# Constant matmuls in the waits at the stage seams, and four of eight inverse row sums spread by DMA

## The edit

`keep_busy` issues matmuls of constant weights (128x128 by 128x512, 16 bit) into a PSUM bank whose contents are not yet in use. It is called at the seams of the stages: 4 in a projection that has a predecessor's sums to finish, 7 and 3 at the start of each attention, 6 and 4 around the first sums in the second layer, and 9 ahead of that layer's second score pass. In the projection, the predecessor's last sums are moved ahead of the terms that need the low part of x. Chunks 2 to 5 of the inverse row sums are no longer spread by matmuls: eight DMAs with a broadcast source put them into four SBUF buffers, and `normalise` reads those.

```diff
+BY_DMA = [2, 3, 4, 5]
+BY_PE = [c for c in range(NC) if c not in BY_DMA]
+BUFFERS = range(4)
...
+        def keep_busy(bank, times):
+            for _ in range(times):
+                nc.tensor.matmul(bank, wq[0][:, 0, 0:128], wq[0][:, 0, 0:CH], start=True, stop=True)
...                                          # projection, unit(c, k)
                         if n == 0:
                             pe.wait_ge(s_xh, c + 1)
+                        if n == 2 and c == 0 and k == 0 and between:
+                            between(pe)
                         if n == 2:
                             pe.wait_ge(s_xl, c + 1)
...
+                if between:
+                    keep_busy(slot(5), 4)
                 for c in range(NC):
                     unit(c, 0)
-                    if c == 0 and between:
-                        between(pe)
                     unit(c, 1)
                     value_unit(c)
...                                          # attention
                 if free:
                     pe.wait_ge(*free)
+                keep_busy(both, 7)
                 pe.wait_ge(s_ev, NC - 1)
                 pe.wait_ge(s_ve, NC - 1)
                 scores(0, 0)
+                keep_busy(both, 3)
                 pe.wait_ge(s_ev, NC)
...                                          # second layer
+            Rb = [junk[:, k, :].rearrange("p (g n) -> p g n", n=CH) for k in range(2)] + [z, res]
...
                 broadcast(0)
                 if between:
+                    keep_busy(slot(0), 6)
                     between(pe)
+                    keep_busy(slot(0), 4)
                 for c in range(NC):
-                    if c + 1 < NC:
+                    if c + 1 in BY_PE:
                         broadcast(c + 1)
                     for t in range(CT):
                         project(c, t)
...
+                pe.wait_ge(s_free, len(SIDES))
+                keep_busy(psL, 9)
                 pe.wait_ge(s_row, 16)
...                                          # normalise, on VectorE
-                    dve.wait_ge(s_bc, c + 1)
-                    nc.vector.tensor_tensor(O[:, :, cs], O[:, :, cs],
-                                            spread_to(c).rearrange("p (g n) -> p g n", n=CH), ALU.mult
-                                            ).then_inc(s_norm, 1)
+                    if c in BY_PE:
+                        dve.wait_ge(s_bc, BY_PE.index(c) + 1)
+                        inverse = spread_to(c).rearrange("p (g n) -> p g n", n=CH)
+                    else:
+                        turn, k = divmod(BY_DMA.index(c), len(BUFFERS))
+                        dve.wait_ge(s_rb[k], 16 * NG * (turn + 1))
+                        inverse = Rb[k]
+                    nc.vector.tensor_tensor(O[:, :, cs], O[:, :, cs], inverse, ALU.mult).then_inc(s_norm, 1)
...
+            def spread_rows(sp, dram, n):
+                c, k = BY_DMA[n], n % len(BUFFERS)
+                cs = slice(c * CH, (c + 1) * CH)
+                for g in range(NG):
+                    sp.dma_start(Rb[k][:, g, :], r_dram[dram, g * G:(g + 1) * G, cs].unsqueeze(1)
+                                 .broadcast_to([G, D, CH])).then_inc(s_rb[k], 16)
...                                          # sync of the second layer
+                if b is not None:
+                    sp.wait_ge(behind.signals["l_free"], NC)
+                for n in BUFFERS:
+                    spread_rows(sp, dram, n)
                 sp.wait_ge(s_rec, 1)
```

More of the change, by code:

```diff
@@ L632, in second_layer @@
             s_bc = sem(root, "s_bc")
+            s_rb = [sem(root, f"s_rb{k}") for k in BUFFERS]
             s_norm = sem(root, "s_norm")
@@ L718, in broadcast @@
                     if c:
-                        pe.wait_ge(s_norm, c)
+                        pe.wait_ge(s_norm, BY_PE[BY_PE.index(c) - 1] + 1)
                     if c == 1 and between:
@@ L1123, in sync @@
                 rows(2)
+                for n in range(len(BUFFERS), len(BY_DMA)):
+                    sp.wait_ge(s_norm, BY_DMA[n - len(BUFFERS)] + 1)
+                    spread_rows(sp, dram, n)
                 sp.dma_start(ww_sb, ww.rearrange("(t p) o -> p t o", p=128)).then_inc(s_ww, 16)
@@ L1151, in second_layer @@
                     s_pa, s_pb, s_side, s_free, s_gp, s_gh, s_s0, s_mx, s_m16, s_mb, s_e0, s_n, s_tr, s_t, s_row, s_r1,
-                    s_s, s_e, s_h, s_l, s_y, s_yf, s_res, s_st] + s_rc
+                    s_s, s_e, s_h, s_l, s_y, s_yf, s_res, s_st] + s_rc + s_rb
             signals = dict(rows=rows_ahead, yf=s_yf, st=s_st)
```

## What the kernel has to compute

```python
# x: (2, 256, 64, 64); per sample N = 4096 pixels
# layer 0: attention over pixels, 8 heads of 32 channels
qkv = einsum('oc,bchw->bohw', w_qkv, x)
scores = einsum('bhdi,bhdj->bhij', q, k) / sqrt(32)
out = einsum('bhij,bhdj->bhdi', softmax(scores), v)
x = einsum('oc,bchw->bohw', w_proj, out) + x
# layer 1: non-local block, keys and values max-pooled 2x2 to 1024 pixels
g = maxpool2(conv1x1(x, g_w, g_b)); phi = maxpool2(conv1x1(x[:, 64:], phi_w, phi_b))
theta = conv1x1(x[:, :64], theta_w, theta_b)
y = softmax(theta^T phi) g^T
x = batchnorm(conv1x1(y, W_w, W_b)) + x
```

## Where the time went without the edit

| what | value |
|---|---|
| time, median of 3 (lowest to highest) | 2533.55 us (2532.65 to 2535.04) |
| profiled execution: time, span | 2534.94 us, 2532.8 us |
| TensorE busy | 2454.7 us, 97% |
| ScalarE busy | 2262.0 us, 89% |
| VectorE busy | 2155.1 us, 85% |
| POOL busy | 456.6 us, 18% |
| chain that ended last | ACT 62%, PE 22%, issue 7%, DVE 6%, DMA 3% |
| granted TensorE clock over the span | 0.99 |
| granted clock, 4 us windows from 524, 1036, 1040, 1044, 1152 us | 0.62, 0.62, 0.50, 0.60, 0.63 |
| the same in sample 1, from 1776, 2288, 2292, 2296, 2404 us | 0.71, 0.71, 0.50, 0.51, 0.72 |

### Its profile

How to read it: one execution, slowest core, us unless ns; L and a number is a source line. 1 busy time by engine, 2 the same in 40 slices (tenths; PEclk the granted TensorE clock), 3 DMA queues, 4 the chain that set the end, 5 groups by cost and what they waited for, 6 DMA issues and landing times.

```text
span 2532.8 us, 62453 instructions
## 1 busy us (share of the span) xinstructions
PE 2454.7 (97%) x27054; PEld 782.1 (31%) x27054; DVE 2155.1 (85%) x1386; ACT 2262.0 (89%) x2510; POOL 456.6 (18%) x652
## 2 busy tenths in 40 slices
PE   8999999989999999999999999999899999999998
PEld 3222222242222222344442222222422222223443
DVE  6899999969999999796578999999799999997954
ACT  7999999979999999566589999999799999994663
POOL 0222222202222222110002222222022222220200
PEclk9999999999999999999999999999999999999999
DMA  3777777716777777201227777777177777771011
GB/s 113 148 147 143 147 147 144 147 44 136 145 148 144 147 147 143 57 1 69 85 67 147 146 145 146 149 143 145 40 145 145 148 144 146 148 143 24 1 59 42
DMA packets 94288, 296.13 MB, mean 117 GB/s; under 512 B 18640, under 2 KB 19728, under 8 KB 93744
## 3 DMA queue, kind: packets, MB, share of 16 engines
q0 software_dynamic: 73728, 268.47, 52.9%
q1 hardware_dynamic: 20288, 23.72, 2.9%
HBM read 14.75 MB, written 8.68 MB: 9 GB/s over the span
## 4 chain that ended last, share of the span: by engine, by line
ACT 62%; PE 22%; issue 7%; DVE 6%; DMA 3%; ACTq 0%; POOL 0%; DVEq 0%
ACT arena L505 40%; ACT arena L504 20%; PE psOL L835 7%; DVE arena L549 4%; PE scores L298 3%; DMA arena<-arena 3%; PE scores L734 2%; PE psOL L761 1%; PE scores L309 1%; PE scores L822 1%; PE scores L823 1%; PE scores L812 1%; PE scores L813 1%; PE scores L746 1%; PE psOL L724 1%
## 5 line engine op out<-in xcount | busy, mean ns | idle before, releaser
L549 DVE TENSOR_TENSOR arena<-arena 128x2048 f32<-128x2048 f32 x704 | 1613.4, 2292 | 98.9 <-ACT arena L505 39.6
L505 ACT ACTIVATE arena<-scores 128x1536 f32<-128x1536 f32 x1024 | 1547.4, 1511 | 0.0
L435 PE MATMUL psOL<-arena 128*32 128x512 f32 (+1 forms) x11264 | 1079.2, 484 | 2.9 <-ACT arena L505 1.4
L424 PE MATMUL psOL<-arena 32*128 32x512 f16 x3072 | 838.7, 379 | 14.7 <-ACT arena L504 13.5
L424 PE MATMUL scores<-arena 32*128 32x512 f16 x9216 | 845.7, 379 | 0.0
L504 ACT ACTIVATE arena<-psOL 128x512 f32<-128x512 f32 x1024 | 663.5, 648 | 1.5 <-PE scores L424 1.4
L575 POOL DMA_DIRECT2D arena<-arena x448 | 388.4, 890 | 1135.3 <-ACT arena L505 822.6
L424 PEld LDWEIGHTS psOL<-arena 32*128 32x128 f16 x3072 | 206.6, 92 | 829.5 <-ACT arena L504 704.6
L435 PEld LDWEIGHTS psOL<-arena 128*32 128x32 f32 x11264 | 268.0, 108 | 519.1 <-issue 431.5
L424 PEld LDWEIGHTS scores<-arena 32*128 32x128 f16 x9216 | 220.3, 92 | 0.0
L835 PE MATMUL psOL<-arena 128*128 128x512 f16 x768 | 170.3, 379 | 0.0
(11 more groups left out here) (116 smaller groups left out, 1418.1 us busy)
## 6 DMA issues: line engine op xcount, KB each, us to landing
arena<-arena POOLq DMA_DIRECT2D x512, 512.0 KB, 5.3
X<-in_x SPq DMA_DIRECT2D x16, 512.0 KB, 4.5
out<-arena SPq DMA_DIRECT2D x32, 256.0 KB, 2.0
arena<-pool_inv SPq DMA_DIRECT2D x2, 2048.0 KB, 8.0
arena<-in_w_qkv SPq DMA_DIRECT2D x1, 768.0 KB, 4.3
Ls<-L SPq DMA_DIRECT2D x32, 8.0 KB
att_inv<-Ls SPq DMA_DIRECT2D x32, 8.0 KB
arena<-in_W_w SPq DMA_DIRECT2D x2, 256.0 KB, 2.7
```

Source lines behind the costliest of these rows:

```text
L424: last = nc.tensor.matmul(dst[h], K[rows, kp, j * 128:(j + 1) * 128], Q[rows, qp, cs], start=(n == 0), stop=(n == 2))
L435: last = nc.tensor.matmul(both[h * D:(h + 1) * D, lo:hi], V[:, j, h * D:(h + 1) * D], P[:, r + h, lo:hi], start=(j == 0), stop=(j == JT - 1))
L505: nc.scalar.activation(P[:, r + 1:r + G, :], bank[n % 2].rearrange("p (u n) -> p u n", n=CH), ACT.Exp, scale=SCORE).then_inc(s_exp, 1)
L549: nc.vector.tensor_tensor(acc[:], old, P[:, r:r + G, :], ALU.add).then_inc(s_add, 1)
```

## Expected

Attention, most of the span, was left alone; at the seams TensorE sets the pace, its clock halved after idle time. Terms 7 + 6 + 6 + 2 - 2 = 19 us, less about 2 for remaining dips, gave 2517 us, likeliest 2507 to 2527.

## Timing with the edit

Change in run time: -0.46%.

The kernel after took 2521.85 us (median of 6, 2520.38 to 2522.41), the kernel before 2532.91 us beside it (median of 6, 2531.12 to 2535.04). The ratio is 0.9954, 95% interval 0.9943 to 0.9966: faster by about 11 us, inside the predicted range of 2507 to 2527 us and short of the predicted 16.5 us. The profiled execution after has a span of 2520.7 us, 12.1 less than before, and a mean granted clock of 0.997 against 0.99.

What follows compares the result with a forecast made beforehand.

Steps and rivals of the forecast that it cites:

- running the predecessor's last sums while TensorE waits for the low part of x: At the second projection, doing the sums in TensorE's 2.69 us wait at full clock frees about 3 us a sample, 6 us.
- The DMAs are off the path: In the second layer's rescaling, spreading chunks by DMA was taken to put no DMA time on the path.
- 6 us for the matmuls that they replace: In the rescaling, dropping the 1.06 us matmul spread saves 0.75 us a chunk, four chunks, two samples: 6 us.
- 7 us for a held clock: Entering the second layer, fillers mostly in waits hold TensorE's clock and save 3.5 us in each sample, 7 in all.
- 0.75 us for each chunk: In the rescaling's 6 us step, dropping the 1.06 us spread saves only 0.75 us, as VectorE soon takes over.
- The other two terms: Fillers ahead of the second score pass: about 1 us a sample, 2 in all; fillers at attention starts: minus 2.
- the charge of 0.8 us four times: At attention starts, seven fillers delay scores by 1.5 us, partly hidden; 1 us returns for avoided dips: minus 2.

## Looking back

### Why the direction was right and the gain was a third smaller

**The main cause of the 11 us is the new order at the second projections.** The forecast counted 6 us for running the predecessor's last sums while TensorE waits for the low part of x (x is split into a high and a low 16-bit part, and VectorE computes the low one). The two places, one a sample, gave 3.61 and 3.28 us, 6.9 in all. With that move alone the kernel took 2528.50 us where the kernel before took 2539.22 beside it, a ratio of 0.9959 (0.9946 to 0.9973), where the full change has 0.9954, and the span from the last exp of one attention to the first eviction of the projection behind it took the same 9.73 us, in place of 13.34. This term was right. The 10.4 us that the ratio stands for are more than the 6.9 of these two seams, which lie at the low end of its interval (6.8 to 13.7 us); where the rest would come from is not shown. The gain at the seam needs none of the constant matmuls: the sums themselves keep TensorE busy 3.16 of the 4 us ahead of the stretch in which the clock had been 0.62, and it stays at 1.00.

**"The DMAs are off the path" is the step that failed.** The forecast took the four spreads by DMA as free and counted 6 us for the matmuls that they replace. But VectorE waited 2.80 us (sample 0) and 2.88 us (sample 1) for the rows of chunk 2, the first that DMAs spread, and TensorE waited for VectorE. The DMAs moved 98 GB/s at a DMA share of 0.26, so the 0.5 MB of a chunk take over 5 us, and they can only be issued once the buffers are free of the attention's sums: the first was issued 0.6 us ahead of the first output projection (1035.15 and 1035.73 us), and VectorE could go on 8.6 us after that issue. With all chunks spread by TensorE again, the stretch from the first output projection to the last theta and phi convolution took 46.5 us, and with the spreads by DMA 46.7 and 47.0: beside the constant matmuls they were worth nothing. With DMAs spreading chunks 3 to 6 in place of 2 to 5, so that the first is needed later, VectorE had no such wait, the stretch took 43.8 us, and the kernel 2516.21 us against 2539.22 for the kernel before, ratio 0.9913. What was counted as a saving had been turned into a wait.

**Two terms were added up that shorten the same stretch.** The forecast counted 7 us for a held clock and 6 us for the spreads as if each came on top of the other. From the second layer's first spread to its last theta and phi convolution the two samples took 57.7 and 57.6 us with the new order alone, 53.2 and 55.5 with the constant matmuls added, 53.4 and 52.3 with the DMAs added instead, and 53.3 and 55.0 with both. A TensorE that comes earlier waits longer for chunk 2: VectorE's wait for it was 2.8 and 2.9 us in the full change, and 1.4 and 1.2 us without the constant matmuls. The ratios say the same within their noise: 0.9959 with the order alone, 0.9948 and 0.9941 with either addition, 0.9954 with both.

**The saving in a chunk's step was overstated as well.** The forecast counted 0.75 us for each chunk that no longer needs a matmul spread, a step of 5.25 us in place of 6. VectorE was busy 5.28 of the 5.98 us before, but the steps with rows from a DMA took 5.41 us, 0.57 less: TensorE waits 0.51 us in most of them for the low part that VectorE computes.

**Holding the clock at the entry to the second layer gave 2.8 us, not 7.** In sample 0 the constant matmuls coincided with a clock of 1.00, and two chunks of projection (sixteen matmuls) ran in 7.13 us, where at 0.50 the first eight had taken 6.72. But much of the time saved was then spent in the wait for chunk 2: with the constant matmuls and all chunks spread by TensorE the two entries took 14.89 and 17.24 us, 5.2 us less than before in all. In sample 1 of the full change nothing was gained (17.98 us from the first spread to the first theta and phi before, 17.99 after): the first spread waited 1.26 us for its rows, the clock fell while the six constant matmuls ran, which then took 2.06 us in place of 1.47 and delayed the sums behind them; it fell again, to 0.57, after TensorE's 2.86 us wait for the normalisation of chunk 2. After the like wait of 2.79 us in sample 0, with TensorE busy 2.87 and 2.35 of 4 us in two windows, it stayed at 1.00. The Trainium skill, page "TensorE: Matmul & The Clock Gate", section "What's actually happening", says that a gate halves the array's clock or lets it through whole, depending on how busy the array has recently been. By that rule, the trace agrees in sample 1: 1.14 us busy of 4, and 0.57 in the next window.

**The other two terms came out in size; for the first the reason given is not shown.** At the second score passes the clock stayed up and 2.1 us were gained, as the forecast had it from nine constant matmuls. Yet in the full change without any constant matmul both passes took the same 9.66 us, and with the matmuls and the DMAs on chunks 3 to 6 one took 10.90 us. Over all profiled executions five of eight passes took 9.7 us with them and two of eight without, which leaves the credit open. At the attention starts, where seven and three constant matmuls stand ahead of the first scores, the charge of 0.8 us four times was 1.07 three times and 0.4 once, and 1.8 us came back inside the attentions: minus 1.9 where minus 2 was counted. That some comes back through avoided falls of the clock fits: the first attention took 469.6 to 469.9 us in the four profiled executions with constant matmuls and 470.6 to 471.1 in the four without. Charge and return were both larger than counted, and the two errors cancelled by luck.

Taken together and beside the DMAs, the constant matmuls were worth nothing that can be measured: without all of them the kernel took 2520.07 us, ratio 0.9941 (0.9927 to 0.9954), beside 2522.77 us and 0.9953 with them on the same chip. The mean granted clock of the profiled executions was 0.995 without and 0.997 with, so they did raise the clock, in places where little of it reached the end. Without the DMAs they were worth about 3 us beside the new order: 2525.64 us against 2528.50 in one session, with no single runs overlapping.

What stays open is when exactly the clock falls: in two executions of the same full change the second score pass of sample 1 took 9.66 us and 10.30. So part of the lead of chunks 3 to 6 by DMA (ratios 0.9913 and 0.9954, some 10 us) is not shown. Its stages show 6 us; its profiled execution was 3.9 us above its median and lost 3.5 us to falls of the clock at and behind the second score passes, which may be what the others did without.

### What to carry to other kernels

Fill a wait with work that has to be done anyway before filling it with work that hasn't: moving the pending sums into the wait gained 3.6 and 3.3 us at the two seams, and the clock stayed up without a filler. When work goes from a busy engine to the DMAs, ask for the first transfer's issue time, its rate and the moment of its first use, and leave the first piece with the engine if it would be late. Do not add up two savings in the same stretch: ask what the second is still worth once the first has moved the next wait. Price a filler on both sides: in front of work that is ready it costs its full length each time, and what it saves may end in the next wait.

### What the runs showed that had not been expected

A broadcasting DMA whose outermost dimension is the four rows of a group ran at 98 GB/s at a DMA share of 0.26, while loads elsewhere in the same program moved 328 GB/s at a share of 0.85 (the window from 1160 to 1164 us of the kernel before). The eight of sample 0 in the kernel after, issued from 1035.15 us, also held back the issue of the next DMAs of that queue: they occupy 13.40 us of it, and the write of the last chunk's rows was issued only at 1048.60 us, 8.2 us after its data were ready at 1040.4.

The mean clock is a poor guide to the gain: of two profiled executions on the same chip, 0.997 went with 2521.91 us (all three parts of the change) and 0.995 with 2516.34 us (without the constant matmuls).
